# First projection and first attention of a four-stage transformer kernel in one block

### What does this kernel compute?

```python
# _layernorm(x), 16 heads of 8
q = split_heads(hidden_states @ Wq.T + bq)
k = split_heads(hidden_states @ Wk.T + bk)
v = split_heads(hidden_states @ Wv.T + bv)
pos_bias = jnp.transpose(rel_embed[buckets], (2, 0, 1))
proj = (split_heads(hidden_states) @ gru_W.T + gru_b).reshape(B, H, N, 2, 4).sum(-1)
gates = jax.nn.sigmoid(proj)
gate_out = gates[..., 0:1] * (gates[..., 1:2] * gru_const - 1.0) + 2.0
scores = jnp.einsum('bhid,bhjd->bhij', q, k) / sqrt(8) + gate_out * pos_bias[None]
out = jnp.einsum('bhij,bhjd->bhid', jax.nn.softmax(scores, axis=-1), v)
x = x + out @ Wo.T + bo
# then x + routed experts(x), x + attention(x) with 8 heads, x + FFN on FP4-quantised x
```

### Which lines change?

Projection and attention are put in one block, without a barrier between them. Of a chunk's eleven stores SP issues the six of k, and ACT the five of q and the gates, one step later. SP issues a batch's first loads between the stores of later chunks. GpSimd clears the slots of q and k, one after each chunk's inverse deviation, and builds the first gates' diagonals when their chunks are done. PE waits for the last chunk's gate parts and the bias of its k before the first scores. So that both stages fit in SBUF, scratch of the projection lies in `g.attn`, and the diagonals and values in `g.x16` and `g.combT`, which were unused in that time. PE, ACT and DVE have the same computing instructions in attention otherwise.

```diff
 # program
-        phase_project0(nc, g, a)
-        phase_attend0(nc, g, a)
+        with ExitStack() as both, nc.Block() as block:
+            phase_attend0(nc, g, a, both, block)
 # phase_project0
+    flat = g.attn[:, :, :].rearrange("p t e -> p (t e)")
+    ln = norm_scratch(ctx, nc, "a", flat[:, 0:2 * CHUNK]...)
+    xT = flat[:, 2 * CHUNK:4 * CHUNK]...
+    qk32 = flat[:, 4 * CHUNK:8 * CHUNK]...
+    def store_k(sp, n, u):
+        sp.wait_ge(s.qk_parts, done(n))
+        hi, lo = qk16[:, u, 1, 0, :], qk16[:, u, 1, 1, :]
+        for side in range(2):
+            for row, x in enumerate((hi, hi, lo)):
+                sp.dma_start(head_rows(g.d_k, side * H0 * SCORE_ROWS * T, row, n * CHUNK), x).then_inc(stored[u], 16)
+    def stored_batch(eng, b):
+        for u in range(2):
+            eng.wait_ge(stored[u], 16 + 11 * 16 * (b + 1))
 # SP
-                steps(sp, step)
-                for u in range(2):
-                    sp.wait_ge(stored[u], 16 + 11 * 16 * (NC // 2))
+        with sp.Fori(0, NC // 4) as i:
+            store_k(sp, 2 * i, 0)
+            store_k(sp, 2 * i + 1, 1)
 # GpSimd
+        norm_rstd(nc, g, ln, pool, 0, 0, s.var_ready, s.eps_added, s.rstd_ready)
+        for n in range(1, NC):
+            norm_rstd(nc, g, ln, pool, n, n % 2, s.var_ready, s.eps_added, s.rstd_ready)
+            pool.wait_ge(s.rstd_ready, done(n))
+            zero_slot(pool, n - 1)
 # ACT
+        def store_q(n, u):
+            act.wait_ge(s.qk_parts, done(n))
+            for row, x in enumerate((hi, lo, hi)):
+                act.dma_start(head_rows(g.d_q, 0, row, at), x).then_inc(stored[u], 16)
+            act.wait_ge(s.gate_parts, done(n))
+            act.dma_start(g.d_q[:, 3 * D0:3 * D0 + 3:2, tok], twice(g16[:, u, 0, :])).then_inc(stored[u], 16)
+            act.dma_start(g.d_q[:, 3 * D0 + 1:3 * D0 + 2, tok], once(g16[:, u, 1, :])).then_inc(stored[u], 16)
-                steps(act, step)
+        step(0, 0, False)
+        with act.Fori(0, (NC - 2) // 2) as i:
+            for k in (1, 2):
+                step(2 * i + k, k % 2, False)
+                store_q(2 * i + k - 1, 1 - k % 2)
+        step(NC - 1, 1, True)
+        for n in (NC - 2, NC - 1):
+            store_q(n, n % 2)
 # phase_attend0
+    diag = g.x16...
+    vs = g.combT...
+    def zero_slot(pool, i):
+        if i < SLOTS:
+            nc.gpsimd.memset(qs[i][:, :].bitcast(F32), 0.0)
+            for side in range(2):
+                ins = nc.gpsimd.memset(ks[i][side][:, :].bitcast(F32), TWO_ONES)
+            ins.then_inc(s.zeroed, 1)
+            pool.wait_ge(s.zeroed, i + 1)
+        elif i == SLOTS:
+            ... # clears vs and sets its column of ones
 # SP
-                for b in range(B):
-                    sp.sem_inc(m_stored[b], 64)
-                    sp.wait_ge(s.zeroed, b + 1)
-                    load(0, b)
-                store_m(0, 0)
+        def first_load(b):
+            sp.wait_ge(s.zeroed, b + 1)
+            before.stored_batch(sp, b)
+            load(0, b)
+        before.store_k(sp, NC - 4, 0)
+        first_load(0)
+        before.store_k(sp, NC - 3, 1)
+        first_load(1)
+        before.store_k(sp, NC - 2, 0)
+        before.store_k(sp, NC - 1, 1)
+        first_load(2)
+        store_m(0, 0)
+        first_load(3)
 # GpSimd
+                if first:
+                    pool.wait_ge(before.gate_parts, done(2 * b + 1))
+                else:
                     pool.wait_ge(s.av_ready, done(TB * (item - 4) + TB - 1))
 # PE, ahead of the lead
+        pe.wait_ge(before.gate_parts, done(NC - 1))
+        pe.wait_ge(before.k_biased, done(NC - 1))
 # DVE
-                for i in range(SLOTS):
-                    nc.vector.memset(qs[i][:, :].bitcast(F32), 0.0)
-                    for side in range(2):
-                        ins = nc.vector.memset(ks[i][side][:, :].bitcast(F32), TWO_ONES)
-                    ins.then_inc(s.zeroed, 1)
```

More of the change, by code:

```diff
@@ L325, in _, with norm_scratch @@
                     move(i)
-def norm_scratch(ctx, nc, name):
+def norm_scratch(ctx, nc, name, xn=None):
     sb = lambda n, shape: ctx.enter_context(nc.sbuf_tensor(f"{name}_{n}", shape, F32))
@@ L336, in norm_scratch @@
     ln.gap = sb("gap", [P, 1])
-    ln.xn = sb("xn", [P, 2, CT, E])
+    ln.xn = sb("xn", [P, 2, CT, E]) if xn is None else xn
     return ln
@@ L389, in head_rows @@
     return bass.AP(d.tensor, d.offset + base + row * T + at, [[SCORE_ROWS * T, H0], [3 * T, D0], [1, CHUNK]])
[L392 to L444, removed]
-                    for side in range(2):
[L446 to L454, removed]
-                for u in range(2):
-                    sp.sem_inc(stored[u], 16)
-                steps(sp, step)
-                for u in range(2):
-                    sp.wait_ge(stored[u], 16 + 11 * 16 * (NC // 2))
[L461 to L497, removed]
-                steps(act, step)
[L501 to L533, removed]
-                    nc.tensor.matmul(ps[:, GR, 0:CT * H0], g.flip[:, :], gate[:, u, :, :], start=True, stop=True).then_inc(s.gate_turned, 1)
-                steps(pe, step)
-            @block.vector
-            def _(dve):
-                credit(dve, s.var_ready, s.xn_ready, s.v_ready, s.gate_ready, s.gate_parts, s.qk_parts)
-                base = [0]
-                def stats(n, u, link):
-                    norm_stats(nc, ln, g.x, n, u, link, s.var_ready)
-                def apply(n, u):
-                    dve.wait_ge(s.rstd_ready, done(n))
-                    dve.wait_ge(s.x_turned, done(n - 2))
-                    norm_apply(nc, ln, g.x, n, u, s.xn_ready)
-                dve.wait_ge(g.x_loaded, 16)
-                link = chain(dve, dchain)
-                stats(0, 0, link)
-                stats(1, 1, link)
-                apply(0, 0)
-                def step(n, u, last):
-                    ahead = not isinstance(n, int)
-                    link = chain(dve, dchain, 2 + (LINKS + 1) * n if ahead else 2 + LINKS * n + NC - 2)
-                    if not last:
-                        apply(n + 1, 1 - u)
-                    if ahead:
-                        stats(n + 2, u, link)
-                    dve.wait_ge(s.sig_ready, done(n))
-                    link(nc.vector.tensor_tensor(gpre[:, u, :, :], sig[:, u, 1, :, :], g.gconst[:, :].rearrange("p (a h) -> p a h", a=1).to_broadcast([P, CT, H0]), ALU.mult))
-                    link(nc.vector.scalar_tensor_tensor(gpre[:, u, :, :], gpre[:, u, :, :], -1.0, sig[:, u, 0, :, :], ALU.add, ALU.mult))
-                    dve.wait_ge(s.gate_turned, done(n - 2))
-                    nc.vector.tensor_scalar(gate[:, u, :, :], gpre[:, u, :, :], 2.0, None, ALU.add).then_inc(s.gate_ready, 1)
-                    dve.wait_ge(stored[u], 16 + (n - u) * (11 * 16 // 2))
-                    for i, ready in enumerate((s.q_biased, s.k_biased)):
-                        dve.wait_ge(ready, done(n))
-                        ins = nc.vector.tensor_copy(qk16[:, u, i, 0, :], qk32[:, u, i, :])
-                    link(ins)
-                    for i in range(2):
-                        ins = nc.vector.tensor_tensor(qk16[:, u, i, 1, :], qk32[:, u, i, :], qk16[:, u, i, 0, :], ALU.subtract)
-                    ins.then_inc(s.qk_parts, 1)
-                    dve.wait_ge(s.v_psum, done(n))
-                    nc.vector.tensor_tensor(g.v[:, bass.ds(n * CT, CT), :], ps[:, V, :].rearrange("p (t e) -> p t e", t=CT),
-                                            g.bvo[:, 0:1, :].to_broadcast([P, CT, E]), ALU.add).then_inc(s.v_ready, 1)
-                    dve.wait_ge(s.gate_turned, done(n))
-                    rev = ps[:, GR, 0:CT * H0].rearrange("p (t h) -> p h t", t=CT)
-                    tiles = bass.ds(n * CT, CT)
-                    nc.vector.tensor_copy(g16[:, u, 0, :], ps[0:H0, GT, :])
-                    link(nc.vector.tensor_copy(g.grev[:, 0, :, tiles], rev))
-                    nc.vector.tensor_tensor(g.grev[:, 1, :, tiles], rev, g.grev[:, 0, :, tiles], ALU.subtract)
-                    nc.vector.tensor_tensor(g16[:, u, 1, :], ps[0:H0, GT, :], g16[:, u, 0, :], ALU.subtract).then_inc(s.gate_parts, 1)
-                steps(dve, step)
@@ new lines, in phase_project0, with _, move_xT, step @@
+def phase_project0(nc, g, a, ctx, block, zero_slot):
+    sb = lambda name, shape, dt=F32: ctx.enter_context(nc.sbuf_tensor(name, shape, dt))
+    sem = lambda name: ctx.enter_context(nc.semaphore(name))
+    flat = g.attn[:, :, :].rearrange("p t e -> p (t e)")
+    ln = norm_scratch(ctx, nc, "a", flat[:, 0:2 * CHUNK].rearrange("p (u k e) -> p u k e", u=2, k=CT))
+    xT = flat[:, 2 * CHUNK:4 * CHUNK].rearrange("p (u t) -> p u t", u=2)
+    qk32 = flat[:, 4 * CHUNK:8 * CHUNK].rearrange("p (u i t) -> p u i t", u=2, i=2)
+    qk16 = sb("a_qk16", [P, 2, 2, 2, CHUNK], F16)
+    sig = sb("a_sig", [P, 2, 2, CT, H0])
+    gate = sb("a_gate", [P, 2, CT, H0])
+    gpre = sb("a_gpre", [P, 2, CT, H0])
+    g16 = sb("a_g16", [H0, 2, 2, CHUNK], F16)
+    ps = g.ps
```

(149 more changed lines are left out.)

763 lines of the change are left out of this document (384 added, 379 removed).

### What does the profiler show before the change?

How to read it: one execution, slowest core, us unless ns; L and a number is a source line. 1 busy time by engine, 2 the same in 40 slices (tenths; PEclk the granted TensorE clock), 3 DMA queues, 4 the chain that set the end, 5 groups by cost and what they waited for, 6 DMA issues and landing times. The chain is left out here.

```text
span 2296.0 us, 56479 instructions
## 1 busy us (share of the span) xinstructions
PE 2004.4 (87%) x17787; PEld 1018.4 (44%) x17787; DVE 1625.2 (71%) x3441; ACT 1348.2 (59%) x2150; POOL 1099.2 (48%) x987
## 2 busy tenths in 40 slices
PE   5569999999999999975799759999999999998576
PEld 3324444444444444444344214444444444444355
DVE  4778888888888888767565776666666666664696
ACT  2226666666666666542455437777777777777121
POOL 1132322232223222414355317877877787877464
PEclk8869999999999999986899979999999999999787
DMA  5521111122112211100000460011111011100000
GB/s 133 156 62 51 55 54 49 50 55 53 49 50 55 53 49 51 47 11 1 1 1 0 154 194 29 29 41 28 41 28 42 28 42 28 42 14 1 0 14 23
DMA packets 127050, 107.03 MB, mean 47 GB/s; under 512 B 39636, under 2 KB 102724, under 8 KB 126956
## 3 DMA queue, kind: packets, MB, share of 16 engines
q1 hardware_dynamic: 124640, 103.37, 16.5%
q10 hardware_dynamic: 2316, 2.64, 0.4%
HBM read 76.01 MB, written 29.53 MB: 46 GB/s over the span
## 5 line engine op out<-in xcount | busy, mean ns | idle before, releaser
L1048 DVE TENSOR_REDUCE b_mx<-psum 128x1 f32<-128x512 f32 x1024 | 663.8, 686 | 145.7 <-PE psum L867 82.6
L1032 ACT ACTIVATE b_prob<-psum 128x1024 f32<-128x1024 f32 x512 | 524.3, 1024 | 319.8 <-PE psum L899 319.7
L1806 POOL TENSOR_TENSOR f_plo<-f_prob,f_phi 128x512 f16<-128x512 f32 x512 | 587.6, 1158 | 169.4 <-ACT f_phi L1931 144.2
L1949 DVE TENSOR_REDUCE f_mx<-psum 128x1 f32<-128x512 f32 x512 | 328.7, 683 | 169.0 <-PE psum L1826 167.9
L1930 ACT ACTIVATE f_prob<-psum 128x512 f32<-128x512 f32 x512 | 308.1, 602 | 158.1 <-PE psum L1837 153.4
L947 PE MATMUL psum<-b_prob,b_v 128*32 128x256 f32 x4096 | 328.3, 392 | 1.6 <-ACT b_prob L1032 0.5
L1931 ACT ACTIVATE f_phi<-psum 128x512 f16<-128x512 f32 x512 | 306.4, 598 | 0.0
L805 POOL COPY b_v<-v 128x64 f32 x64 | 15.2, 238 | 596.1 <-PE psum L947 595.8
L899 PE MATMUL psum<-b_diag,b_toep 128*128 128x79 f16 (+1 forms) x4224 | 267.4, 208 | 0.0
L899 PEld LDWEIGHTS psum<-b_diag,b_toep 128*128 128x128 f16 x4224 | 235.9, 99 | 9.1 <-issue 2.6
L808 POOL TENSOR_TENSOR b_diag<-flip,grev 128x1024 f16<-128x1024 f16 x128 | 239.8, 1895 | 0.0
(11 more groups left out here) (312 smaller groups left out, 3407.4 us busy)
## 6 DMA issues: line engine op xcount, KB each, us to landing
d_qk<-e_qk SPq DMA_DIRECT2D x64, 256.0 KB, 2.6
b_toep<-d_line SPq DMA_DIRECT2D x128, 64.0 KB
f_qa<-d_qk SPq DMA_DIRECT2D x64, 128.0 KB, 2.8
f_ka<-d_qk SPq DMA_DIRECT2D x64, 128.0 KB, 2.9
b_q<-d_q SPq DMA_DIRECT2D x128, 54.0 KB
d_k<-a_qk SPq DMA_DIRECT2D x48, 128.0 KB, 2.3
b_toep<-d_line SPq DMA_DIRECT2D x128, 32.0 KB
b_q<-b_m SPq DMA_DIRECT2D x256, 1.0 KB
```

Source lines behind the costliest of these rows:

```text
L1032: nc.scalar.activation(prob[:, t % 4, :].rearrange("p (a n) -> p a n", a=2), ps[:, EXP + 2 * (t % 2):EXP + 2 * (t % 2) + 2, :], ACT.Exp).t ...
L1048: nc.vector.tensor_reduce(mx[:, b, t, half:half + 1], ps[:, bank, :], AX.X, ALU.max).then_inc(s.max_read, 1)
L1806: nc.gpsimd.tensor_tensor(plo[:, t % 4, at], prob[:, t % 4, at], phi[:, t % 4, at], ALU.subtract).then_inc(s.plo_ready, 1)
L1949: nc.vector.tensor_reduce(mx[:, b, t, half:half + 1], ps[:, MAX + half, :], AX.X, ALU.max).then_inc(s.max_read, 1)
```

### What were the times without the change?

| | |
|---|---|
| median of 3 runs | 2294.89 us (2293.07 to 2296.41) |
| profiled execution, its own time | 2297.82 us |
| span of the profile | 2296.0 us |
| busy: PE, PEld | 2004.4 (87%), 1018.4 (44%) |
| busy: DVE, ACT, POOL | 1625.2 (71%), 1348.2 (59%), 1099.2 (48%) |
| mean granted clock of PE | 0.942 of full speed |
| DMA | 107.03 MB, mean 47 GB/s |

### What did the forecast say?

The prediction took DVE to bound the projection and SP's store and load issues its end. From 2294.9 us it took 22.5 for PE's earlier start and 2.0 for the lead: 2270.4 us, predicted as 2270, range 2262 to 2281.

### Faster or slower?

New time over old: 0.9885, so faster.

| | before | after |
|---|---|---|
| median of 16 runs | 2298.59 us (2292.88 to 2321.16) | 2272.85 us (2269.13 to 2323.18) |
| ratio, 95% interval | | 0.9885 [0.9865, 0.9905] |
| span of the profile | 2296.0 us | 2270.8 us |
| PE's first score of attention | 124.75 us | 108.60 us |
| first exponential (ACT) | 148.2 us | 131.4 us |

The account below looks back on a forecast made before the run.

Parts of the forecast that it names:

- the two terms that it counts: Between projection and attention: 22.5 us from PE's earlier first scores, and 2.0 us from a faster start of attention.
- what it counted as nothing: Mid-projection, steady attention and everything behind it: no gain and no loss, 0 us.
- DVE keeps its pace: Projection: SP's six k stores (3.81 us) and ACT's five (about 3.2 us) fit in a chunk of about 7.3 us.
- The way to slower: Projection: ACT's issues stretch a chunk from 7.3 to about 11 us, eight lose 29 us, 2299 us; slower had chance 0.03.
- PE starts at 102.2 us: Attention's first scores: PE needs only chunk 7's gate parts, at 100.7 plus 1.5 us allowed back; 22.5 us gained.
- The lead gives 2 us more: PE's first 22 us of attention: idling 4 to 5 us instead of 27 may keep full clock; up to 5.5 us, 2 counted.
- nothing is given back: Steady attention and everything behind it: the work stays the same, so none of the gain is lost, 0 us.

### Why was the prediction right, and where its steps failed?

The prediction was 2270 us, a gain of 24.5; 2272.85 us were measured, a gain of 25.7 by the medians. The direction and the mechanism held: SP's issues after the projection were the limit, and the loads now go out before the projection ends. That the sum came out so close is luck: the two terms that it counts were 7.7 us too large together, and what it counted as nothing gave 8.4 us.

- **Main cause of the outcome: SP's first loads go out at 83.88 us instead of 116.01, between the projection's stores.** PE's first score came at 108.60 us instead of 124.75, and the first exponential at 131.4 instead of 148.2: 16.8 of the 25.2 us between the two profiles. With the first loads put back behind all k stores, and all else kept, PE waited for a load again and the first exponential came at 143.3 us, so 11.9 us are the early loads. With all stores back on SP it came at 136.6, so the second queue is worth 5.2 us, most of it behind PE's start: PE started only 0.6 us later, but SP was 8 us late with the rows of maxima. The two amounts come from undoing one part each and need not add up. The missing wait for all stores and the early clearing were not undone by themselves.
- **"DVE keeps its pace" while ACT issues five stores a chunk.** Right. A chunk's issues took ACT 2.02 + 0.38 + 0.34 us, and DVE was busy 9.54 of 10 us, as before, until GpSimd's first diagonals. The way to slower, ACT holding up the chunk, didn't happen.
- **PE starts at 102.2 us, with 1.5 us allowed back for SP's order and DMA.** Wrong: 108.60, released by DVE's last gate parts. The step missed what GpSimd would do. It begins the first diagonals at 87 us, under DVE's last normalisation. DVE's four instructions then took 6.12 us instead of 1.10, a small TENSOR_SCALAR 1.77 instead of 0.20, and two casts 2.45 instead of 0.76: 8.3 us. With the diagonals of batches 1 to 3 held back these fell to 2.76, 0.20 and 0.76 us and PE started at 102.09. Loads were no cause: with them moved behind 110 us the normalisation still took 6.12 us. Three of DVE's four instructions lasted as long as the multiplication of GpSimd beside each (1.98 to 2.04 us against 1.94 to 2.22), the fourth 0.33 us beside a copy of 0.30, while a DVE instruction that reads PSUM kept its 0.67 us beside the first of these multiplications. The Trainium skill, page "SBUF — State Buffer", section "Who interferes with whom", says that DVE and GpSimd share a port pair, that a DVE tensor_scalar or cast within SBUF can need it, and that whoever comes second blocks for the whole instruction. The trace agrees, with the numbers above.
- **The lead gives 2 us more, because a PE that idles less may keep full clock.** It measured 0.7 us. PE idled 3.2 us instead of 27.5 us and did begin the lead at full clock: 512 columns took 0.38 us, and 0.60 us before. But after about 1.7 us the clock fell. From 110 to 120 us it was 0.51, the lower level of 1.2 GHz, with PE busy for 5.75 of 10 us. With the diagonals held PE idled 4.2 us and the lead ran at the lower level from its first matmul (0.60 us). A shorter idle time ahead of the lead was not enough.
- **"Steady attention and everything behind it keep their work, so nothing is given back."** True of the work, and the first attention took 863.2 us after 863.6. But the second attention, untouched, took 726.6 us instead of 732.6. ACT's branch at the end of that stage's loop took 2.4 to 2.6 us in the kernel before and 0.25 to 0.28 us after. In the kernel before, with 46 or 48 satisfied waits added in an idle time of ACT, it also took 0.25 to 0.28 us and the stage 726.7 and 726.6 us; with 44, one instruction less, 2.41 to 2.57 us and 753.1 us. So it is where the loop lies in ACT's instructions. The change had moved it, by the stores that it gave to ACT. Counted in ACT's traced instructions, this loop of 288 runs free when it starts at the 702nd, 703rd or 718th and stalls when it starts at the 678th or 701st, so an edge lies just ahead of the 702nd. The Trainium skill, page "Runtime: NRT & Kernel Launch", section "Instruction fetch mechanics", says that a sequencer holds two pages of 256 instructions and that a taken branch to a target outside of them stalls for a fetch. The trace agrees with the stall: in each round of the stalling loop five packets of instructions went out on ACT's queue, and none in the rounds of the free one. The starts fit two such pages, too. But the packets had 8192 bytes each, and what the chip fetches by such a packet was not told apart, so the size of a page is not shown here.

In the terms of the sum, 22.5 us for PE's start measured 16.15, 2 us for the lead 0.7, and the rest, counted as zero, 8.4, of which 6.0 are the place of ACT's loop. The remaining 2.4 us, spread over the other stages, were not traced to a cause; between executions these stages differ by as much (from the last exponential to the end it was 181.5 to 184.7 us in the eight profiles). Left open as well is why PE stands still for 4.2 to 5.4 us at the end of some rounds of the first attention's loop; it did so in the profiles of all six experiments, and in neither profile of the main comparison.

### What carries over to other kernels?

When work is moved under another stage, look at what each engine will now do beside it. GpSimd's "idle" time under DVE's TENSOR_SCALAR and casts within SBUF was not free, and holding its work back until the critical instructions are through started PE 6.5 us earlier. When an untouched loop changes its time, look at the gap behind its branch, and compare the packet counts of the instruction queues before looking for data effects; a one-instruction pad in an idle time tells. Comparing stage by stage from the traces protects from totals that come out right for the wrong reasons.

### What did the runs show of the hardware that was not expected?

- A taken branch of ACT cost 0.25 us or 2.4 to 2.6 us by the loop's place in its code, and with the edge one instruction behind the loop's start a second stop of 3.1 us followed.
- PE's stop at its loop in the first attention came with nine packets of 16.4 KB on q8 each time, and lengthened a round by about 7 us. It came in no, one, three, four or six of the rounds.
- Two consecutive semaphore waits of ACT share one instruction: 46 waits showed as 23 of 0.08 us each.
- GpSimd's float16 multiplication of 128x1024 took about 1.9 us alone and held a DVE instruction that takes 0.2 us alone for 1.77 us.
